# Graph attention with an expert layer on one core: pads, weights, block rounds and flag of the end part rearranged

## The edit

The pads get fixed places: the first 128 rows of a region for its even expert, the last 128 for its odd one, with tokens following inward, and the short block of an expert comes to lie against the pads. So the pads no longer depend on the counts; SyncE writes them during the last eight strips, four experts for each, and the pad function that three engines ran after the plan is gone. The plan takes the shift (`lead`) into account. Weights are loaded in the same eight strips. TensorE reads W2 (with b2 as row 64 and zeros below it) in place, by a register that it loads for each block; VectorE's copy of it is gone. W1 and b1 lie side by side and are copied in one ScalarE instruction. Rounds have twelve blocks, result buffers are three, and the last steps of the strips are written out. The flag is made inside the last two strips' steps, and two memsets move or come in at the start.

```diff
-RING = 6
+RING = 12
+STORES = 3
+TAIL = 3
...
-        w1_sb = sb("w1_sb", [P, E, DH, H])
-        b1_t = sb("b1_t", [H, E])
-        w2_sb = sb("w2_sb", [H + 1, E, D])
+        w1_sb = sb("w1_sb", [P, E, DH * H + 1])
+        w2_sb = sb("w2_sb", [P, E, D])
...
-        w2_b = [sb(f"w2_b{i}", [P, D]) for i in range(2)]
-        yb = [sb(f"yb{i}", [P, D]) for i in range(2)]
-        tok = [sb(f"tok{i}", [P, 1], u32) for i in range(2)]
+        yb = [sb(f"yb{i}", [P, D]) for i in range(STORES)]
+        tok = [sb(f"tok{i}", [P, 1], u32) for i in range(STORES)]
...
-            peeled(max(4, NS - LAG - 2), NS - LAG + 2)
-            loop(NS - LAG + 2, NS - 2)
-            peeled(NS - 2, NS + 2)
+            peeled(max(4, NS - LAG - 2), NS + 2)
...
-        def pad_experts(eng, first, end, done):
-            eng.wait_ge(v_plan, PLAN_PADS)
...
+            def load_weights(part):
+                if part == 0:
+                    sp.wait_ge(v_xn, NS + 2 * GROUP)
+                    sp.nop(nofuse=True)
+                    sp.wait_ge(w2_zero, 1)
+                    sp.nop(nofuse=True)
+                    sp.dma_start(w2_sb[H:H + 1, :, :], b2.rearrange("(o e) n -> o e n", o=1)).then_inc(ffn_in, 16)
+                    with nc.allow_non_contiguous_dma(reason="a small matrix, transposed"):
+                        sp.dma_start(w1_sb[0:H, :, DH * H], b1.rearrange("e n -> n e")).then_inc(ffn_in, 16)
+                quarter = E // LAG
+                e = part * quarter
+                sp.dma_start(w2_sb[0:H, e:e + quarter, :], W2[e:e + quarter].rearrange("e k n -> k e n")).then_inc(ffn_in, 16)
+                for h in range(DH):
+                    sp.dma_start(w1_sb[:, e:e + quarter, h * H:(h + 1) * H],
+                                 W1[e:e + quarter, h * P:(h + 1) * P, :].rearrange("e p n -> p e n")).then_inc(ffn_in, 16)
+
+            def load_pads(part):
+                for e in range(part * E // LAG, (part + 1) * E // LAG):
+                    at = e // 2 * SPAN + e % 2 * (SPAN - P)
+                    sp.dma_start(region[at:at + P, :], pad_row[:, :]).then_inc(pad_out, 16)
...
-                if isinstance(u, int) and u >= NS - 2:
-                    load_weights(u)
+                if isinstance(u, int) and NS - LAG <= u < NS:
+                    load_weights(u - NS + LAG)
+                    load_pads(u - NS + LAG)
...
-            pad_experts(sp, 0, 10, pad_out)
-            sp.wait_ge(pad_out, 16 * 20)
-            sp.nop(nofuse=True)
-            sp.wait_ge(pad_out_pool, 16 * (E - 20))
+            sp.wait_ge(pad_out, 16 * E)
...
+            pool.wait_ge(pl_rs, 1)
+            pool.nop(nofuse=True)
+            pool.memset(w2_sb[H:P, :, :], 0.0).then_inc(w2_zero, 1)
...
-                act.activation(b1_b[r % 2][:, :], b1_t[:, bass.ds(e, 1)], ACT.Copy)
-                act.activation(w1_b[r % 2][:, :, 0:H],
-                               w1_sb[:, bass.ds(e, 1), :, :].rearrange("p o h n -> p (o h) n"), ACT.Copy).then_inc(a_w1, 1)
+                act.activation(w1_b[r % 2][:, 0:DH * H + 1], w1_sb[:, bass.ds(e, 1), :].rearrange("p o n -> p (o n)"),
+                               ACT.Copy).then_inc(a_w1, 1)
...
+                if isinstance(u, int) and u == NS - 1:
+                    flag_parts()
+                if isinstance(u, int) and u == NS:
+                    flag_sum()
...
+            v.wait_ge(v_plan, planned(v.scalar_tensor_tensor(out=lead[:, :], in0=nbf[:, :], scalar=float(P), in1=tokens[:, :],
+                                                             op0=ALU.mult, op1=ALU.subtract)))
+            pick(7, le, lead)
+            v.wait_ge(v_plan, planned(v.tensor_tensor(plan[:, 2:3], plan[:, 2:3], plan[:, 7:8], ALU.subtract)))
...
-                if not isinstance(b, int) or b > 1:
-                    v.wait_ge(y_out[r % 2], (b - r % 2) * 8)
+                if not isinstance(b, int) or b >= STORES:
+                    v.wait_ge(y_out[r % STORES], turn * (16 * RING // STORES) + r // STORES * 16)
...
-            blocks_loop(v, [(copy_w2, 2), (block_norm, 0), (block_rows, 3)])
+            blocks_loop(v, [(block_norm, 0), (block_rows, 3)])
...
+                e = pe.value_load(plan_i[0:1, bass.ds(b + P, 1)], min_val=0, max_val=E - 1)
                 pe.wait_ge(a_hT, b + 1)
-                if isinstance(b, int) and b + 2 >= BLOCKS:
-                    pe.wait_ge(v_w2, b + 1)
-                    pe.nop(nofuse=True)
-                pe.matmul(psO[r % 2][:, 0:D], hT[r % 2][:, :], w2_b[r % 2][:, :],
+                pe.wait_ge(v_y, b + RING - 1)
+                pe.nop(nofuse=True)
+                pe.matmul(psO[r % 2][:, 0:D], hT[r % 2][:, :], w2_sb[:, bass.ds(e, 1), :].rearrange("p o n -> p (o n)"),
                           start=True, stop=True).then_inc(pe_y, 1)
```

More of the change, by code:

```diff
@@ L49, in gat_moe @@
     NULL_ROW = E // 2 * SPAN
-    assert RING % 2 == 0 and 2 * GROUP >= GROUP + GATHERS and BLOCKS // RING <= E and LAG % 2 == 0 and NS % (2 * GROUP) == 0 and NS >= LAG + 4 and 3 * RING <= BLOCKS <= P
+    assert RING % STORES == 0 and RING % 2 == 0 and TAIL % STORES == 0 and 2 * GROUP >= GROUP + GATHERS and BLOCKS // RING <= E and LAG % 2 == 0 and NS % (2 * GROUP) == 0 and NS >= LAG + 4 and 3 * RING <= BLOCKS <= P
     ctx = ExitStack()
@@ L76, in gat_moe @@
         first_block = sb("first_block", [P, E])
-        pad_shift = sb("pad_shift", [P, E])
+        tokens = sb("tokens", [P, E])
+        lead = sb("lead", [P, E])
         token_no = sb("token_no", [P, NS])
@@ L94, in gat_moe @@
         rb_sb = sb("rb_sb", [P, E])
-        w1_sb = sb("w1_sb", [P, E, DH, H])
-        b1_t = sb("b1_t", [H, E])
-        w2_sb = sb("w2_sb", [H + 1, E, D])
-        w1_flat = w1_sb[:, :, :, :].rearrange("p e h n -> p (e h n)")
+        w1_sb = sb("w1_sb", [P, E, DH * H + 1])
+        w2_sb = sb("w2_sb", [P, E, D])
+        w1_flat = w1_sb[:, :, :].rearrange("p e n -> p (e n)")
         xg = [w1_flat[:, i * GROUP * D:(i + 1) * GROUP * D].rearrange("p (r d) -> p r d", r=GROUP) for i in range(2)]
@@ L185, in gat_moe @@
         nbj = sb("nbj", [P, E], i32)
-        nbf = sb("nbf", [P, E])
-        cum = [sb(f"cum{i}", [P, E]) for i in range(2)]
+        cum = [sb(f"cum{i}", [P, E // 2 + E]) for i in range(3)]
         le = sb("le", [P, E])
@@ L191, in gat_moe @@
         plan_i = sb("plan_i", [1, 2 * P], i32)
-        pad_i = sb("pad_i", [1, E], i32)
         steps_f = sb("steps_f", [1, 2])
         turn_of = sb("turn_of", [1, E])
-        steps_i = sb("steps_i", [1, 4], i32)
+        steps_i = sb("steps_i", [1, 2], i32)
         scores = raw_all[:, :].bitcast(f32)
@@ L201, in gat_moe @@
         dacc = sb("dacc", [P, D])
+        flagm = sb("flagm", [P, 2])
         flagc = sb("flagc", [P, 2])
@@ L208, in gat_moe @@
         xTb = [sb(f"xTb{i}", [P, DH, P]) for i in range(2)]
-        w1_b = [sb(f"w1_b{i}", [P, DH, P]) for i in range(2)]
-        b1_b = [sb(f"b1_b{i}", [H, 1]) for i in range(2)]
-        w2_b = [sb(f"w2_b{i}", [P, D]) for i in range(2)]
+        w1_b = [sb(f"w1_b{i}", [P, H + P]) for i in range(2)]
         hT = [sb(f"hT{i}", [P, P]) for i in range(2)]
-        yb = [sb(f"yb{i}", [P, D]) for i in range(2)]
-        tok = [sb(f"tok{i}", [P, 1], u32) for i in range(2)]
+        yb = [sb(f"yb{i}", [P, D]) for i in range(STORES)]
+        tok = [sb(f"tok{i}", [P, 1], u32) for i in range(STORES)]
         psF = [ps(f"psF{i}", [P, 512]) for i in range(2)]
@@ L297, in gat_moe @@
         a_xb = sem("a_xb")
-        v_w2 = sem("v_w2")
+        w2_zero = sem("w2_zero")
         a_w1 = sem("a_w1")
@@ L303, in gat_moe @@
         v_y = sem("v_y")
-        y_out = [sem(f"y_out{i}") for i in range(2)]
+        y_out = [sem(f"y_out{i}") for i in range(STORES)]
         VP = 8
@@ L353, in gat_moe @@
         DV_STRIP = NS * DV_A + 2 + NS * 2 + 1
-        PLAN_PADS = 2
-        PLAN_ROWS = PLAN_PADS + 27
-        PLAN_STEPS = PLAN_ROWS + 8
+        PLAN_ROWS = 24
+        PLAN_STEPS = PLAN_ROWS + 7
         TURNS = BLOCKS // RING
-        TAIL = 3
         def blocks_loop(eng, stages):
@@ L425, in _ @@
             load_strip(LAG)
-            def load_weights(u):
-                sp.wait_ge(v_post, (u - 1) * VP + 3)
-                sp.nop(nofuse=True)
[L432 to L436, removed]
+            def load_weights(part):
[4 more added lines that the diff above has]
+                    sp.nop(nofuse=True)
                     sp.dma_start(w2_sb[H:H + 1, :, :], b2.rearrange("(o e) n -> o e n", o=1)).then_inc(ffn_in, 16)
                     with nc.allow_non_contiguous_dma(reason="a small matrix, transposed"):
[L439 to L447, removed]
+                        sp.dma_start(w1_sb[0:H, :, DH * H], b1.rearrange("e n -> n e")).then_inc(ffn_in, 16)
[9 more added lines that the diff above has]
+                    sp.dma_start(region[at:at + P, :], pad_row[:, :]).then_inc(pad_out, 16)
             def step(u, par, do):
@@ L540, in _ @@
```

(114 more changed lines are left out.)

15 lines of the change are left out of this document (removed).

## The program it belongs to

```python
def gnn(h, adj, W, a):
    Wh = h @ W
    e = (Wh @ a[:256, 0])[:, None] + (Wh @ a[256:, 0])[None, :]
    e = jnp.where(e > 0, e, 0.2 * e)
    attention = softmax(jnp.where(adj > 0, e, -9e15), axis=1)
    return elu(attention @ Wh)

def ffn(xf, router_w, router_b, W1, b1, W2, b2):
    idx = argmax(xf @ router_w.T + router_b, axis=-1)   # one expert for each token
    h = relu(einsum('nd,ndh->nh', xf, W1[idx]) + b1[idx])
    return relu(einsum('nh,nhd->nd', h, W2[idx]) + b2[idx])

x = x + gnn(layernorm(x), adj, W, a)
x = x + ffn(layernorm(x), ...)
```

## The kernel as it stood

| what | value |
|---|---|
| time, median of 3 runs (lowest, highest) | 1339.68 us (1337.54, 1342.95) |
| the profiled execution's own time | 1344.2 us |
| span of the profile | 1342.6 us |
| busy, share of the span: TensorE, VectorE, ScalarE, GpSimd | 67%, 67%, 55%, 47% |
| busy TensorE, VectorE, ScalarE, GpSimd in 1139 to 1164 us | 1.01, 6.99, 0.43, 6.62 us of 25 |
| the same in 1240 to 1280 us (block loop) | 28.19, 23.02, 23.44, 21.08 us of 40 |
| share of the DMA engines' time in 1040 to 1080, 1080 to 1126 us (drain) | 0.22, 0.70 |

### Profiler output for the unedited kernel

The page is one execution under the profiler, slowest core; times in us unless marked ns, Lnnn a source line. Parts: engine busy times, 40 slices in busy tenths (PEclk is TensorE's granted clock), DMA queues, the critical chain, the costliest instruction groups (busy, mean ns, idle before and its releaser), DMA issues.

```text
span 1342.6 us, 25789 instructions
## 1 busy us (share of the span) xinstructions
PE 900.3 (67%) x4011; PEld 574.6 (43%) x4011; DVE 900.6 (67%) x4417; ACT 742.0 (55%) x1359; POOL 634.7 (47%) x650
## 2 busy tenths in 40 slices
PE   3877836766777677667766777677676563277674
PEld 2545524443444444444444444444444442155442
DVE  5776637777777777777777767777776654355553
ACT  2756747656665666566656665666561110155553
POOL 2110145545554555455555554555455561244553
PEclk9998969778777788788888777778877666588998
DMA  6998979989999899999899899999962246543442
GB/s 240 354 328 314 350 279 388 355 317 346 334 332 344 333 337 336 343 326 337 322 333 344 330 337 334 339 326 332 334 224 66 57 99 111 167 117 111 131 124 63
DMA packets 111113, 365.69 MB, mean 272 GB/s; under 512 B 28982, under 2 KB 62223, under 8 KB 78305
## 3 DMA queue, kind: packets, MB, share of 16 engines
q1 hardware_dynamic: 80610, 302.25, 62.9%
q0 software_dynamic: 28288, 61.66, 14.2%
q10 hardware_dynamic: 2176, 1.38, 0.3%
HBM read 352.06 MB, written 32.05 MB: 286 GB/s over the span
## 4 chain that ended last, share of the span: by engine, by line
PE 25%; issue 21%; DVE 19%; DMA 17%; POOL 7%; ACT 3%; another core or an unknown queue 3%; DVEq 2%; POOLq 1%; ACTq 0%; SPq 0%
DMA G_all<-wh_table,idx 9%; PE psF L1472 8%; PE psO L1534 6%; POOL G_all L594 6%; DMA out_x<-yb,tok 3%; PE psW L1461 2%; DMA w_sb<-in_x 2%; PE psW L1504 2%; DMA regions<-x,posu 2%; ACT sg L703 1%; ACT xT L695 1%; PE psW L1520 1%; DVE xn L1137 1%; DVE yb L1405 1%
## 5 line engine op out<-in xcount | busy, mean ns | idle before, releaser
L703 ACT ACTIVATE sg<-raw_all,minus_half 128x2048 fp8e4<-128x2048 int32 x256 | 499.3, 1992 | 0.1
L594 POOL DMA_INDIRECT G_all<-wh_table,idx x384 | 411.9, 1073 | 136.6 <-issue 127.8
L1472 PE MATMUL psF<-sg,fold_w 128*128 128x512 fp8e4 x1024 | 327.7, 478 | 0.0
L616 POOL DMA_INDIRECT regions<-x,posu x64 | 67.4, 1054 | 298.3 <-DVE idx L1028 162.6
L717 ACT ACTIVATE hh<-psO,rden 128x256 f32<-128x256 f32 x64 | 30.3, 474 | 293.3 <-DVE xn L1137 293.3
L1534 PE MATMUL psO<-G_all,diag 128*128 128x256 f32 x640 | 184.5, 443 | 6.0 <-DVE diag L1093 3.6
L1472 PEld LDWEIGHTS psF<-sg,fold_w 128*128 128x128 fp8e4 x1024 | 113.1, 118 | 143.9 <-issue 87.8
L1534 PEld LDWEIGHTS psO<-G_all,diag 128*128 128x128 f32 x640 | 139.4, 228 | 27.0 <-issue 6.7
L1520 PE MATMUL psW<-slot_s,to_row 128*128 128x11 f32 x128 | 34.3, 343 | 142.8 <-DVE slot_s L1064 125.8
L657 POOL DMA_INDIRECT out_x<-yb,tok x81 | 83.4, 1029 | 89.6 <-DVE yb L1405 72.4
L870 DVE MAX8 top_word<-psF 128x8 f32<-128x256 f32 x256 | 102.5, 424 | 11.4 <-PE psF L1474 5.1
(11 more groups left out here) (218 smaller groups left out, 1815.6 us busy)
## 6 DMA issues: line engine op xcount, KB each, us to landing
raw_all<-in_adj SPq DMA_DIRECT2D x256, 1024.0 KB
xb<-regions SPq DMA_DIRECT2D x84, 130.0 KB
wh_table<-G_all POOLq DMA_DIRECT2D x8, 1040.0 KB, 10.2
w_sb<-in_x SPq DMA_DIRECT2D x8, 1024.0 KB, 8.9
xr<-in_x SPq DMA_DIRECT2D x64, 128.0 KB
G_all<-wh_table,idx POOLq DMA_INDIRECT x384
w_sb<-in_L_ffn_W SPq DMA_DIRECT2D x2, 1024.0 KB
w_sb<-in_L_ffn_W SPq DMA_DIRECT2D x4, 512.0 KB
```

Of the source, the lines that this page charges most:

```text
L594: pool.indirect_dma_start(out=G[par][:, k, :], out_offset=None, in_=table[:, :], in_offset=bass.IndirectOffsetOnAxis(ap=idx[par][:, k:k + ...
L616: pool.indirect_dma_start(out=region[:, :], out_offset=bass.IndirectOffsetOnAxis(ap=posu[par][:, 0:1], axis=0), in_=x1[par][:, :], in_offs ...
L703: act.activation(sg[par][:, q, :], raw[q], ACT.Sign, bias=minus_half[:, 0:1], saturate=False).then_inc(a_sg, 1)
L1472: pe.matmul(words, fold_w[:, j, :], sg[par][:, 2 * h:2 * h + 2, j * WORDS:(j + 1) * WORDS], start=(j == 0), stop=False)
```

## Forecast, written ahead of the run

The prediction took three parts of the last 320 us to set the end: the gap ahead of the blocks, the block loop and the drain. 15 + 28 - 4 = 39 us saved gave 1301 us, range 1284 to 1320.

## Timing with the edit

Change in run time: -2.3%.

| | before | after |
|---|---|---|
| time, median of 8 runs (lowest, highest) | 1339.60 us (1337.33, 1343.57) | 1309.58 us (1305.06, 1313.94) |
| ratio, 95% interval | | 0.9772, 0.9749 to 0.9794 |
| span of the profile | 1342.6 us | 1304.4 us |

The kernel became 30 us faster. The two profiled executions differ by 38.2 us, because that of before was slower than its median and that of after faster (1344.2 and 1306.05 us in device time). The stages are therefore read from the traces, and the total from the medians.

The account below looks back on a forecast made before the run.

Parts of the forecast that it names:

- three terms: Last 320 us: gap ahead of the blocks 15 us saved, block loop 28 us saved, drain 4 us lost.
- The gap ahead of the blocks: Between strips and expert blocks: with pads written earlier, the load follows the plan by about 1.5 us; 15 us saved in all.
- the shorter plan and the earlier flag: Ahead of the blocks: fewer planning steps and the earlier flag start and end the plan some 2.5 us sooner.
- The block loop: In the expert blocks: a third result buffer removes nearly all of VectorE's 29.2 us store wait; 28 us saved in the loop.
- the 1.65 us that were left for a block: Block loop: one block goes from 2.0 us to 1.65 us, 80 x 0.35 = 28 us saved.
- TensorE's new register load: Block loop: TensorE loads the expert number ahead of each block's last matmul, so 1.65 us expected despite GpSimd's possible 1.30 us.
- The removal of VectorE's copy, the joined copy on ScalarE and the rounds of twelve: Block loop: VectorE loses its W2 copy and register load, ScalarE a small copy, half the round boundaries go; no separate size.
- The drain: Last eight strips: weights and pads cost 1 us a strip, less 4 us for the disturbance that goes; 4 us lost.
- the gather that was charged: In the drain: a gather took 8.10 us to land while weights were being loaded; 1 us charged for each strip.

## Afterwards

### Why the prediction was right about the gain, and where its terms were off

It forecast a gain of 39 us from three terms, 1301 us in all with a range of 1284 to 1320; 30 us came, and the time lies inside the range. The main cause is the third result buffer, which took VectorE's wait for stores out of the block loop (14.8 us with this buffer alone in the old kernel, by the traces); the second is that the pads no longer stand between the plan and the first block (11.9 us). That the total came so near is in part luck: in the traces the loop brought 11 us less than forecast, the drain 10 us more, and 5 us came ahead of the first strip, where nothing was forecast.

**The gap ahead of the blocks: right about the pads, wrong about the plan.** The step was that the pads alone stand between the plan and the first load, and that the load would follow the plan by 1.5 us. It follows by 1.74. With the pads written behind the plan again the gap was 11.9 us longer in the trace, and the time 11.6 us by the medians. Of the forecast 15 us the trace shows 12.9: the missing 2 are the shorter plan and the earlier flag, for which 2.5 us were counted. From the last strip's place to the end of the plan it is 11.3 us before and 11.0 after. The plan's own instructions did shrink from 8.3 to 7.2 us, and VectorE is past its branch on the flag 0.8 us after the last strip's place, where that took 2.3. But then it stands idle for 2.83 us ahead of the plan, where it was 0.53, and waits for nothing that the program asks for. The DMA view of these microseconds, 1129 to 1132, has one packet of the queue that it labels instructions:

```profile
q14 instruction: 1, 0.01, 1.1%
```

Such a packet of 8192 bytes starts 0.9 us after that branch in all six traced kernels that make the flag early, and all six idle there for 2.7 to 2.9 us; in the two that make it late, none lies between the branch and the plan. So the early flag seems to have been paid back by the loading of code behind the branch; whose instructions the packet held the trace doesn't say, and no run tested it.

**The block loop: the mechanism was right, the size was off.** The step was that a third result buffer removes VectorE's wait for stores. That is the main cause of the faster loop: with two stores under way again the changed kernel's blocks took 2.05 us instead of 1.79, and with the third buffer alone the old kernel's blocks fell from 2.0 to 1.81. The failed part is the 1.65 us that were left for a block, worth 28 us; measured are 1.79 us and 16.7. The reason given for the 1.65, TensorE's new register load, was wrong too: with that load taken out a block took 1.784 us. The removal of VectorE's copy, the joined copy on ScalarE and the rounds of twelve, all counted as gains, brought about 2 us together, as far as two traces tell. VectorE had slack once the stores no longer held it: its waits moved to TensorE's last matmul (34.3 us) and to the loads of blocks (26 us in the loop), while SyncE's wait for a free buffer went from 31.2 us to 0.7.

What holds 1.79 us is settled in part. SyncE, which now issues loads without a wait, stalls in the loop, and with its register load gone a block took 1.715 us; with TensorE's gone as well, 1.682. The rest are pauses of 1 to 2 us every few blocks in which several engines wait for TensorE's signals; their cause is open. Without them GpSimd's 1.27 us for a store would be the next floor (an estimate from its 0.97 us for the instruction and 0.30 between two).

**The drain: wrong sign.** The step was that pads and weights, spread over eight strips, would delay each gather by 1 us, for a loss of 4 us. The drain became 6.0 us shorter, and the gather that was charged landed in 4.60 us instead of 8.10. The weights, brought in small parts, cost the first six steps nothing that shows, and the last two steps, 29.3 us while the weights came in one burst, took 24.7. No run put the burst back alone, but the eight traces agree with this reading: the last two steps took 29.1 and 29.3 us at a DMA share of 0.77 and 0.79 (the two kernels with the burst), 24.7 to 26.1 at 0.59 to 0.64, and 22.8 at 0.51 without pads. TensorE's granted clock is not what made them shorter: two of the changed kernels had 0.63 there, where the kernel before had 0.62, and took 25.4 and 25.6 us. Only the pads have a price: without them the drain took 102.2 us, with them 104.3 to 105.4.

**What was not forecast.** The trace of after starts its first strip 5.1 us earlier, at 191.0 us. The five variants of the changed kernel began it at 190.2 to 194.0 us, the kernel before at 196.1 and with the third buffer at 193.6, so 1 to 3 us of it may be the memset that moved to the start; no run put that back alone.

**The sum of the causes.** Between the two traces, 38 us apart, the loop gave 16.7 us, nearly all of it from the third buffer, the gap 12.9, nearly all of it from the pads, the drain 6.0 and the start 5.1. The times bear out the two main causes less exactly: the pads put back cost 11.6 us by the medians; with two stores under way again it is 18 us by the medians and 10 by the ratios to the kernel before; the third buffer alone gave the old kernel 5 to 13 us. The rest of the change is too small to be told from the spread of the times.

Of the store's landing the Trainium skill, page "DMA: Bandwidth & Descriptors", section "Anatomy of one DMA — SWDGE (gpsimd) path", says that a DMA issued from GpSimd carries some 2 us of fixed time, most of it until the target memory has confirmed the last byte. By its formula, 2.0 us + bytes / 436e3, a full block's store of 131,072 bytes would take 2.3 us (an estimate). With two stores under way in the changed kernel the trace shows somewhat more: 2.73 us from the start of one store's instruction (1203.54) until VectorE goes on (1206.27), 1.63 of them after the instruction has ended, and 2.8 us in the middle case of the 47 refills that had to wait. The measured time is the one that the cycle of a buffer goes by.

### What to carry to other kernels

Count the whole cycle of a buffer, from its filling through the other engine's start, the issue and the landing to the next filling, and divide by the number of buffers; where that is longer than the engines' work for one piece, try another buffer before taking instructions off them (here 14.8 us against about 2). Writes that depend on a result computed late may be given fixed places, so that they can be done earlier: here they cost 2 to 3 us in the drain instead of 12 behind the plan. In these traces small transfers spread over eight steps disturbed less than one burst in two.

### What the runs showed of the hardware

SyncE stalls where nothing is waited for. The quickest loads with their register read mostly start 1.12 us apart in the changed kernel, but single instructions of any kind, moves among them, can last 0.7 us. In the view of one line of the changed kernel (shortest, median, longest in ns; first and last start in us):

```profile
L486 SPq FUSED_REGOPS  x156: 3/42/721, 1140.4 to 1288.6; - x156
L486 SPq TENSOR_LOAD <-plan_i x84: 3/267/708, 1140.1 to 1287.8; - x84
L486 SPq SEQ_ASSERT  x84: 3/18/707, 1140.6 to 1288.6; - x84
```

An instruction that takes 18 ns in the middle case took 707 once. In the block loop of the changed kernel 48 of SyncE's 750 instructions lasted 0.56 to 0.76 us; with the blocks loaded from fixed places, without a register, it was 5 of 263. The number of instructions alone doesn't make the stalls: the kernel before, where SyncE waited for free buffers, had 17 in 795. What SyncE waits for in them the trace doesn't name.
